# A two-layer tower on one core: 32-row score tiles, a three-product form of two convolutions, and four elementwise steps on GpSimd

## The chip, the cores and the metric

The kernel runs on one core of a Trainium2 chip. Its time is device microseconds from the start to the end of one execution, the median of three runs. One further execution was profiled; the stretches, waits and durations below come from that one.

## The reference, cut to what matters

The program has two layers. The first is a token encoder followed by an attention whose scores decay with distance; the second is a mixture of experts, a windowed attention and a routed feed-forward network. Only the first is touched here. For 128 images of 128 channels x 64 joints x 3 it computes

```
h = layernorm(x)                                  # over 64 x 3
h = relu(conv2d(h, conv1_w 128x128x5x3, pad 2,1)) # 3 columns in, 3 out
h = layernorm(h)
h = relu(conv2d(h, conv2_w 128x128x5x2, pad 2,0)) # 3 columns in, 2 out
h = layernorm(h)
h = relu(conv2d(h, conv3_w 256x128x5x2, pad 2,0)) # 2 columns in, 1 out
res = layernorm(concat halves); h = res @ out_w + out_b
# attention within each image: 128 tokens, 8 heads of 8, causal mask
x  = layernorm(h);  low = causal conv1d(x, 5 taps);  hid = layernorm(...)
q, k, v = hid @ wq, wk, wv;   scores = mask(q @ k.T)
p_ = softmax(scores);  dist = sqrt(clip((total - cumsum(p_)) * pos))
scores = scores * clip(exp(-gamma * dist));  p = softmax(scores)
h = h + (p @ v) @ out_w
```

## The kernel before

All of the first stage is in `token_attention_stage` (L142 to L810). It works on pairs of images: 64 pairs, one per body. Five engine blocks (SyncE, GpSimd, VectorE, ScalarE, TensorE) each run their own written-out list of steps, `body(t, par, live)`, once for each t, in order; `each_pair` (L51) unrolls the first bodies, loops over four at a time, and unrolls the last ones. `live(d)` marks a step that works in body t on pair t - d, so the list is a software pipeline, here 8 bodies deep. The engines meet only through semaphores: `after` (L35) waits for a step, `freed` (L88) for a reader of a PSUM bank or buffer. The order in each list is written out and each engine issues it strictly in order. TensorE's matmuls are f32; the trace shows each as two weight loads and two passes.

What the change and the steps of the prediction touch:

- Convolution 1 is three groups of five matmuls into `c1` (3 output columns of two images): L808 with the middle weights over 384 columns at the end of a body, L682 and L697 with the outer weights over 256 columns in the next. Convolution 2 is L750 and L783 into `c2`, 256 columns each. ScalarE's L592 and L661 add the bias and take the relu; VectorE's L409 to L443 (conv 1) and L524 to L544, L397 (conv 2) do the norms that follow, with two instructions each, one per image.
- Scores: L755 and L773 make keys and queries; ScalarE's L636 makes eight copies of the keys, each with one head's rows kept (`hm`); L799 is six matmuls with 64 rows (all heads of one image) and 512 columns, the two images on the two halves of the array; L800 and L802 add the mask; ScalarE's L665 copies the scores out.
- Softmax with distances, on 128 rows (two images of 64 queries) of 1536 numbers (8 heads x 64 keys for the lower 64 queries, 8 x 128 for the upper): VectorE takes the maximum (L379) and subtracts it (L384), ScalarE takes exp (L585), VectorE sums from the right (L405, a scan) and multiplies with the positions (L463); GpSimd divides by the total (L351, a half of 512 and one of 1024 elements); ScalarE takes ln and exp twice (L657, L561, L577); VectorE multiplies with the scores (L402), takes the maximum (L495) and subtracts it (L506); ScalarE takes exp (L619); TensorE transposes and multiplies with the values (L678, L693, L714, L736, L738); VectorE divides (L477 to L484).
- Norms: VectorE's L390 (xh, before the attention) and L469 (resn, after conv 3); GpSimd's L355 keeps a copy of h for the end.

## Time and profile before

| | us |
|---|---|
| median of three runs | 3093.07 (3090.16 to 3095.26) |
| the profiled execution | 3100.97 |
| its span, first to last instruction | 3099.1 |
| TensorE busy | 2917.6 (94%) |
| VectorE busy | 2531.7 (82%) |
| ScalarE busy | 1875.5 (61%) |
| GpSimd busy | 739.4 (24%) |

Busy shares are means over both stages, and a busy TensorE isn't one at its peak, since matmuls overlap. What a step of the first stage is worth is read from a stretch of its loop: from the busy times there, from who waits for whom, and from the distance of one group's start to the next. Granted clock is the share of TensorE's full clock that it was given in a stretch.

### The profile page before, as it was taken

How to read it: one execution, taken by the hardware profiler on the slowest of the kernel's cores; microseconds unless marked ns; L12 is line 12 of the kernel's file. 1: busy time of each engine (PE TensorE's matmuls, PEld its weight loads, DVE VectorE, ACT ScalarE, POOL GpSimd, SP SyncE). 2: the span in 40 equal slices, each digit the busy share in tenths (PEclk: the TensorE clock that was granted, in tenths of full speed). 3: DMA queues.
4: the chain of work that ended last, by engine and by line, in shares of the span. 5: the costliest groups of instructions: out<-in, count | busy, mean ns of one | idle time of the engine just before them, and what ended most of it. 6: DMA issues, size and time to landing. Idle time of an engine off the chain costs nothing. (4 is left out here: it accounts for less than half of the span.)

```text
span 3099.1 us, 69268 instructions
## 1 busy us (share of the span) xinstructions
PE 2917.6 (94%) x23056; PEld 2343.6 (76%) x23120; DVE 2531.7 (82%) x7846; ACT 1875.5 (61%) x4485; POOL 739.4 (24%) x1372
## 2 busy tenths in 40 slices
PE   5999999999999999999999997579999999999998
PEld 3778778778778778787787785468877778787786
DVE  3799899999999899999999987248877777777784
ACT  1565656655656656566566655257767776776674
POOL 0011011110110110110110111135544445454442
PEclk9999999999999999999999996569999999999998
DMA  2000000000000000000000000100000000000000
GB/s 85 9 9 7 9 9 6 9 9 6 9 9 6 9 8 7 9 7 9 9 7 9 9 1 1 37 1 10 15 14 14 13 12 13 13 13 11 13 14 17
DMA packets 51739, 36.83 MB, mean 12 GB/s; under 512 B 23574, under 2 KB 50456, under 8 KB 51352
## 3 DMA queue, kind: packets, MB, share of 16 engines
q1 hardware_dynamic: 51480, 33.40, 4.1%
q8 instruction: 160, 2.62, 0.3%
q14 instruction: 99, 0.81, 0.1%
HBM read 29.18 MB, written 4.19 MB: 11 GB/s over the span
## 5 line engine op out<-in xcount | busy, mean ns | idle before, releaser
L351 POOL TENSOR_TENSOR ta_Dd<-ta_Dd,ta_rT 128x512 f32<-128x512 f32 (+1 forms) x128 | 187.5, 1483 | 1711.1 <-DVE ta_Dd L463 1711.1
L808 PE MATMUL psum<-ta_cin,ta_w 128*128 128x384 f32 x640 | 223.7, 495 | 14.6 <-DVE ta_cin L513 10.5
L636 ACT ACTIVATE ta_KT<-psum,ta_hm 128x128 f32<-128x128 f32 x512 | 138.9, 382 | 145.9 <-PE psum L755 145.9
L405 DVE TENSOR_TENSOR_SCAN ta_R<-ta_cont,ta_E 128x1536 f32<-128x1536 f32 x64 | 214.9, 3357 | 0.6 <-ACT ta_E L585 0.6
L665 ACT ACTIVATE ta_Ss<-psum 128x1536 f32<-128x1536 f32 x64 | 92.8, 1450 | 185.7 <-PE psum L802 185.7
L808 PEld LDWEIGHTS psum<-ta_cin,ta_w 128*128 128x128 f32 x640 | 116.4, 190 | 98.1 <-DVE ta_cin L513 26.4
L799 PE MATMUL psum<-ta_KT,ta_QT 64*64 64x512 f32 x768 | 182.6, 609 | 0.8 <-ACT ta_QT L654 0.8
L402 DVE SCALAR_TENSOR_TENSOR ta_Dd<-ta_Dd,ta_Ss 128x1536 f32<-128x1536 f32 x64 | 112.5, 1758 | 75.4 <-ACT ta_Dd L577 75.4
L750 PE MATMUL psum<-ta_cin,ta_w 128*128 128x256 f32 x640 | 165.9, 410 | 3.6 <-DVE ta_cin L443 3.6
L727 PE MATMUL psum<-ta_cin,ta_w 128*128 128x128 f32 x1280 | 159.8, 279 | 0.0
L710 PE MATMUL psum<-ta_cin,ta_w 128*128 128x128 f32 x1280 | 155.6, 276 | 0.0
L1331 PE MATMUL psum<-ly_tokT,ly_w 128*128 128x256 f32 x512 | 147.3, 438 | 6.6 <-DVE ly_G L1059 5.9
L727 PEld LDWEIGHTS psum<-ta_cin,ta_w 128*128 128x128 f32 x1280 | 147.7, 190 | 4.3
L710 PEld LDWEIGHTS psum<-ta_cin,ta_w 128*128 128x128 f32 x1280 | 150.0, 193 | 0.3 <-DVE ta_cin L397 0.2
L783 PE MATMUL psum<-ta_cin,ta_w 128*128 128x256 f32 x640 | 149.8, 379 | 0.0
L682 PE MATMUL psum<-ta_cin,ta_w 128*128 128x256 f32 x640 | 149.5, 379 | 0.0
L697 PE MATMUL psum<-ta_cin,ta_w 128*128 128x256 f32 x640 | 149.4, 379 | 0.0
L750 PEld LDWEIGHTS psum<-ta_cin,ta_w 128*128 128x128 f32 x640 | 126.0, 205 | 23.5 <-DVE ta_cin L443 4.8
L1325 PE MATMUL psum<-ly_mw,ly_OR 128*128 128x64 f32 x1024 | 136.3, 292 | 4.6 <-DVE ly_OR L1042 4.6
L1340 PE MATMUL psum<-ly_w,ly_G 128*128 128x64 f32 x1024 | 139.0, 280 | 0.0
L1325 PEld LDWEIGHTS psum<-ly_mw,ly_OR 128*128 128x128 f32 x1024 | 133.8, 211 | 6.6 <-DVE ly_OR L1042 5.7
L983 POOL TENSOR_SCALAR ly_tok<-ly_hcur,ly_mv,ly_rstd 128x64 f32<-128x64 f32 x128 | 79.0, 627 | 246.2 <-ACT ly_rstd L1216 246.2
(291 smaller groups left out, 8165.9 us busy)
## 6 DMA issues: line engine op xcount, KB each, us to landing
ta_xin<-in_x_dram SPq DMA_DIRECT2D x64, 192.0 KB, 2.4
ly_wsel<-in_r_wr_dram SPq DMA_DIRECT2D x64, 129.0 KB, 2.1
out_dram<-ly_fin SPq DMA_DIRECT2D x128, 32.0 KB, 2.0
ta_w<-in_w_dram SPq DMA_DIRECT2D x1, 1280.0 KB
ta_w<-in_w_dram SPq DMA_DIRECT2D x1, 960.0 KB
ta_posg<-in_c_pos_dram SPq DMA_DIRECT2D x1, 768.0 KB
ta_cont<-in_c_cont_dram SPq DMA_DIRECT2D x1, 768.0 KB
ta_w<-in_w_dram SPq DMA_DIRECT2D x1, 640.0 KB
```

The costliest lines, as they stand in the source:

```text
L351: i = pool.tensor_tensor(e, e, spread(rT[:, (par - 4) % 2, 8 * k:8 * k + 8], n), ALU.mult)
L405: dve.tensor_tensor_scan(R[:, 0:SA][:, ::-1], cont[:, ::-1], E1[:, ::-1], 0.0, ALU.mult, ALU.add).then_inc(s["scanned"], 1)
L682: i = pe.matmul(c1[:, 1:3], w1[:, kh * 3 + 0], cin1[:, (par - 1) % 2, 0:2, :, kh:kh + J], start=False, stop=False)
L697: i = pe.matmul(c1[:, 0:2], w1[:, kh * 3 + 2], cin1[:, (par - 1) % 2, 1:3, :, kh:kh + J], start=False, stop=kh == 4)
L710: i = pe.matmul(c3[:, 0], w3[:, kh * 2 + kw, 0:128], cin3[:, (par - 2) % 2, kw, :, kh:kh + J], start=n == 0, stop=n == len(taps2) - 1)
L727: i = pe.matmul(c3[:, 1], w3[:, kh * 2 + kw, 128:256], cin3[:, (par - 2) % 2, kw, :, kh:kh + J], start=n == 0, stop=n == len(taps2) - 1)
L750: i = pe.matmul(c2, w2[:, kh * 2 + 0], cin2[:, (par - 1) % 2, 0:2, :, kh:kh + J], start=kh == 0, stop=False)
L783: i = pe.matmul(c2, w2[:, kh * 2 + 1], cin2[:, (par - 1) % 2, 1:3, :, kh:kh + J], start=False, stop=kh == 4)
L799: pe.matmul(bank[r], QT[r, HALF * k:HALF * k + HALF], KT[r, h0:h0 + 512 // n, 0:n], start=True, stop=False, skip_group_check=True)
L808: i = pe.matmul(c1, w1[:, kh * 3 + 1], cin1[:, par % 2, 0:3, :, kh:kh + J], start=kh == 0, stop=False)
L1325: i = pe.matmul(M1[:, 64 * k:64 * k + 64], OR[:, n // 2, n % 2, k].rearrange("p g t -> p (g t)"), mw[:, n // 2, n % 2], start=n == 0, stop ...
L1331: i = pe.matmul(psum[:, 2 + e // 2, 256 * (e % 2):256 * (e % 2) + 256], w1[:, e], tokT[:, (par - 3) % 2], start=True, stop=True)
```

## The change

- Convolution 1 and 2 in a form with three products. For two output columns that share weights, the sum of two weights times the middle input column is one product (`c1[:, 3]`, `c2[:, 2]`), and the other two use differences of input columns (`cd1`, `cd2`). GpSimd makes the differences, the weight sums `w1s` and `w2s` are made once. ScalarE copies the shared product out (`rc1`, `rc2`) and VectorE adds it to the two columns in PSUM (`sum1`, `sum2`) before the relu. Conv 1 goes from 15 matmuls with 4480 columns to 25 with 3840, conv 2 from 10 with 2560 to 15 with 1920.
- Scores in tiles of 32 rows (four heads of one image) with 256 columns: twelve matmuls instead of six, on four row groups; four key copies instead of eight.
- Both subtractions of the maximum and the norms xh and resn go from VectorE to GpSimd.
- All lists are in a new order, and the pipeline is 11 bodies deep; several small statistics have two buffers.
- The new order of VectorE in a body: statistics of the input, normed2 (input of conv 3), scaled0, sum1, statistics and norm of hid and of conv 1's output, scaled1, the scan, normed1 (input of conv 2), the last addition, distances (dist1), the clamp with the scores (s2), the division by the sums (reciprocals, the 16-element product, att), normed0 (input of conv 1), statistics of conv 3, h, maximum 1, statistics of h, sum2, maximum 2, statistics of conv 2 and scaled2. Of TensorE: low conv, values, conv 3 (with transposes between), output, keys, queries, probabilities times values, transposes, first part of conv 2, scores, projection, second part of conv 2, transposes, conv 1. GpSimd's order is that of the diff, and ScalarE's rstd3 stands behind its exp, hT, PT2 and V steps.

```diff
...
+w1s, w2s = sb("w1s", [128, 5, 128]), sb("w2s", [128, 5, 128])
...
+cd1, cd2 = sb("cd1", [128, 2, 2, 2, J + 4]), sb("cd2", [128, 2, 2, 2, J + 4])
+rc1, rc2 = sb("rc1", [128, 2, 2, J]), sb("rc2", [128, 2, 2, J])
...
-KT = sb("KT", [128, H0, T])
-hm = sb("hm", [128, H0])
+KT = sb("KT", [128, 4, T])
+hm = sb("hm", [128, 4])
...
-c1 = psum[:, 5, 0:384].rearrange("p (w g j) -> p w g j", w=3, g=2)
-c2 = psum[:, 6, 0:256].rearrange("p (w g j) -> p w g j", w=2, g=2)
+c1 = psum[:, 5].rearrange("p (w g j) -> p w g j", w=4, g=2)
+c2 = psum[:, 6, 0:384].rearrange("p (w g j) -> p w g j", w=3, g=2)
 c3 = psum[:, 7, 0:256].rearrange("p (h g j) -> p h g j", h=2, g=2)
+tiles = [(0, 0, 0, S0, 0, True), (1, 1, 0, S2, 0, True), (0, 1, 0, S1, 0, True), (1, 1, 2, S2, 256, False), (0, 1, 2, S1, 256, False), (1, 0, 0, S0, 256, False)]
...
+        w1v, w2v = w1[:].rearrange("p (h w) o -> p h w o", w=3), w2[:].rearrange("p (h w) o -> p h w o", w=2)
+        link(dve.tensor_tensor(w1s[:], w1v[:, :, 1], w1v[:, :, 2], ALU.add))
+        link(dve.tensor_tensor(w2s[:], w2v[:, :, 0], w2v[:, :, 1], ALU.add))
...
 @block.gpsimd
+    xh_n, normed3_n = counter(pool, "xh_n"), counter(pool, "normed3_n")
+        if live(3):
+            after(pool, s["res_turned"], t - 4)
+            counted(pool, normed3_n, ready, s["var3"], s["rstd3"])
+            for g in range(2):
+                i = pool.tensor_scalar(resn[:, (par - 3) % 2, g], y3[:, (par - 3) % 2, g].rearrange("p h j -> p (h j)"), mv[:, 3, (par - 3) % 2, g, 0:1], rstd[:, 3, (par - 3) % 2, g:g + 1],
+                                      ALU.subtract, ALU.mult)
+            i.then_inc(s["normed3"], 1)
         if live(4):
             after(pool, s["h_tok"], t - 3)
             pool.tensor_tensor(h_all[:, bass.ds(t - 4, 1)].rearrange("p u s d -> p (u s) d"), hcur[:, (par - 4) % 2], unit[:], ALU.mult).then_inc(s["h_kept"], 1)
+        if live(1):
+            after(pool, s["normed1"], t)
+            after(pool, s["conv2"], t - 2)
+            pool.tensor_tensor(cd2[:, (par - 1) % 2], cin2[:, (par - 1) % 2, 0:3:2], cin2[:, (par - 1) % 2, 1].unsqueeze(1).to_broadcast([128, 2, 2, J + 4]), ALU.subtract).then_inc(s["cd2"], 1)
+        if live(6):
+            after(pool, s["dist1"], t - 5)
+            after(pool, s["recip1"], t - 5)
+            for k, (e, n) in enumerate(zip(parts(Dd[:, (par - 6) % 2]), (HALF, T))):
+                i = pool.tensor_tensor(e, e, spread(rT[:, (par - 6) % 2, 8 * k:8 * k + 8], n), ALU.mult)
+            i.then_inc(s["d_ready"], 1)
+        if live(4):
+            after(pool, s["x_turned"], t - 4)
+            counted(pool, xh_n, ready, s["var4"], s["rstd4"])
+            for k in range(2):
+                i = pool.tensor_scalar(xh[:, k, 0:D], hcur[:, (par - 4) % 2, k], amv[:, (par - 4) % 2, k, 0:1], arstd[:, (par - 4) % 2, k:k + 1], ALU.subtract, ALU.mult)
+            i.then_inc(s["xh"], 1)
+        if live(0):
+            after(pool, s["normed0"], t + 1)
+            after(pool, s["conv1"], t - 1)
+            pool.tensor_tensor(cd1[:, par % 2], cin1[:, par % 2, 0:3:2], cin1[:, par % 2, 1].unsqueeze(1).to_broadcast([128, 2, 2, J + 4]), ALU.subtract).then_inc(s["cd1"], 1)
+        if live(5):
+            after(pool, s["max1"], t - 4)
+            after(pool, s["scanned"], t - 5)
+            for k, (x, e, n) in enumerate(zip(parts(Ss[:, (par - 5) % 2]), parts(E1[:]), (HALF, T))):
+                i = pool.tensor_tensor(e, x, spread(mx[:, (par - 5) % 2, 0, 8 * k:8 * k + 8], n), ALU.subtract)
+            i.then_inc(s["x1"], 1)
+        if live(7):
+            after(pool, s["max2"], t - 6)
+            for k, (e, n) in enumerate(zip(parts(Dd[:, (par - 7) % 2]), (HALF, T))):
+                i = pool.tensor_tensor(e, e, spread(mx[:, (par - 7) % 2, 1, 8 * k:8 * k + 8], n), ALU.subtract)
+            i.then_inc(s["x2"], 1)
+    each_pair(pool, 7, body, 4, 16)
...
 @block.vector
-            for k, (x, e, n) in enumerate(zip(parts(Ss[:, (par - 4) % 2]), parts(E1[:]), (HALF, T))):
-                i = dve.tensor_tensor(e, x, spread(mx[:, (par - 4) % 2, 0, 8 * k:8 * k + 8], n), ALU.subtract)
-            i.then_inc(s["x1"], 1)
...
-            for k in range(2):
-                i = dve.tensor_scalar(xh[:, k, 0:D], hcur[:, (par - 3) % 2, k], amv[:, (par - 3) % 2, k, 0:1], arstd[:, (par - 3) % 2, k:k + 1], ALU.subtract, ALU.mult)
-            i.then_inc(s["xh"], 1)
...
+        if live(1):
+            after(dve, s["rc1"], t)
+            dve.tensor_tensor(c1[:, 0:2], c1[:, 0:2], rc1[:, (par - 1) % 2].unsqueeze(1).to_broadcast([128, 2, 2, J]), ALU.add).then_inc(s["sum1"], 1)
...
+            after(dve, s["eff"], t - 6)
+            dve.scalar_tensor_tensor(out=Dd[:, (par - 7) % 2], in0=Dd[:, (par - 7) % 2], scalar=1e-5, in1=Ss[:, (par - 7) % 2], op0=ALU.max, op1=ALU.mult).then_inc(s["s2"], 1)
...
-            for g in range(2):
-                i = dve.tensor_scalar(resn[:, (par - 2) % 2, g], y3[:, (par - 2) % 2, g].rearrange("p h j -> p (h j)"), mv[:, 3, (par - 2) % 2, g, 0:1], rstd[:, 3, (par - 2) % 2, g:g + 1],
-                                      ALU.subtract, ALU.mult)
-            i.then_inc(s["normed3"], 1)
...
-        if live(5):
-            after(dve, s["max2"], t - 4)
-            for k, (e, n) in enumerate(zip(parts(Dd[:, (par - 5) % 2]), (HALF, T))):
-                i = dve.tensor_tensor(e, e, spread(mx[:, (par - 5) % 2, 1, 8 * k:8 * k + 8], n), ALU.subtract)
-            i.then_inc(s["x2"], 1)
...
+        if live(1):
+            after(dve, s["rc2"], t)
+            dve.tensor_tensor(c2[:, 0:2], c2[:, 0:2], rc2[:, (par - 1) % 2].unsqueeze(1).to_broadcast([128, 2, 2, J]), ALU.add).then_inc(s["sum2"], 1)
...
 @block.scalar
...
+        if live(1):
+            after(act, s["conv1"], t)
+            after(act, s["sum1"], t - 2)
+            act.activation(rc1[:, (par - 1) % 2], c1[:, 3], ACT.Copy).then_inc(s["rc1"], 1)
+        if live(1):
+            after(act, s["sum1"], t)
+            after(act, s["scaled1"], t - 2)
+            act.activation(y1[:, (par - 1) % 2], c1[:, 0:3], ACT.Relu, bias=bias[:, 0:1]).then_inc(s["act1"], 1)
...
+        if live(5):
+            after(act, s["k_done"], t - 4)
+            after(act, s["s_done"], t - 5)
+            for h in range(4):
+                i = act.activation(KT[:, h], S0[:, 0:T], ACT.Copy, scale=hm[:, h:h + 1])
+            i.then_inc(s["KT"], 1)
...
+        if live(1):
+            after(act, s["conv2"], t)
+            after(act, s["sum2"], t - 2)
+            act.activation(rc2[:, (par - 1) % 2], c2[:, 2], ACT.Copy).then_inc(s["rc2"], 1)
...
 @block.tensor
...
+                i = pe.matmul(c2[:, 2], w2s[:, kh], cin2[:, (par - 1) % 2, 1, :, kh:kh + J], start=kh == 0, stop=kh == 4, skip_group_check=True)
...
-            for bank, k, h0, n in ((S0, 0, 0, HALF), (S1, 1, 0, T), (S2, 1, 4, T)):
+            for n, (rows, k, h0, bank, at, first) in enumerate(tiles):
+                keys, heads = (T, 2) if k else (HALF, 4)
+                if n == 5:
+                    after(pe, s["s_low"], t - 4)
                 for g in range(2):
-                    r = slice(64 * g, 64 * g + 64)
-                    pe.matmul(bank[r], QT[r, HALF * k:HALF * k + HALF], KT[r, h0:h0 + 512 // n, 0:n], start=True, stop=False, skip_group_check=True)
+                    r = slice(64 * g + 32 * rows, 64 * g + 32 * rows + 32)
+                    i = pe.matmul(bank[64 * g:64 * g + 64, at:at + 256], QT[r, HALF * k:HALF * k + HALF], KT[r, h0:h0 + heads, 0:keys], start=first, stop=False, skip_group_check=True)
+                if n == 0:
+                    i.then_inc(s["s_low"], 1)
...
+        if live(1):
+            after(pe, s["cd2"], t)
+            for kh in range(5):
+                for w in range(2):
+                    i = pe.matmul(c2[:, w], w2[:, kh * 2 + w], cd2[:, (par - 1) % 2, w, :, kh:kh + J], start=False, stop=kh == 4, skip_group_check=True)
+            i.then_inc(s["conv2"], 1)
...
+                pe.matmul(c1[:, 1:3], w1[:, kh * 3], cin1[:, par % 2, 0:2, :, kh:kh + J], start=kh == 0, stop=False, skip_group_check=True)
+                i = pe.matmul(c1[:, 2], w1[:, kh * 3 + 1], cin1[:, par % 2, 2, :, kh:kh + J], start=False, stop=False, skip_group_check=True)
...
+        if live(0):
+            after(pe, s["cd1"], t + 1)
+            for kh in range(5):
+                pe.matmul(c1[:, 3], w1s[:, kh], cin1[:, par % 2, 1, :, kh:kh + J], start=False, stop=kh == 4, skip_group_check=True)
+                pe.matmul(c1[:, 0], w1[:, kh * 3 + 1], cd1[:, par % 2, 0, :, kh:kh + J], start=False, stop=kh == 4, skip_group_check=True)
+                i = pe.matmul(c1[:, 1], w1[:, kh * 3 + 2], cd1[:, par % 2, 1, :, kh:kh + J], start=False, stop=kh == 4, skip_group_check=True)
+            i.then_inc(s["conv1"], 1)
+    each_pair(pe, 11, body, 4, 16)
...
-r["c_hm"] = (np.arange(128)[:, None] % D // DK == np.arange(H0)[None]).astype(np.float32)
+r["c_hm"] = (np.arange(128)[:, None] % 32 // DK == np.arange(4)[None]).astype(np.float32)
```

## Rows read from the trace of the kernel before

**Rows 1.** Stretches: span, busy us (instructions) of PE, PEld, DVE, ACT, POOL; clock, DMA

```profile
35.40:229.00 193.60, 186.17 (x1244) 144.20 (x1250) 145.22 (x385) 90.78 (x238) 17.26 (x15) 0.99 0.04 10
...
286.80:317.00 30.20, 30.04 (x212) 23.97 (x214) 27.71 (x73) 17.54 (x41) 3.34 (x3) 0.94 0.03 8
...
812.80:928.40 115.60, 114.38 (x848) 90.85 (x849) 105.85 (x252) 70.53 (x164) 13.38 (x12) 1.00 0.03 8
...
1835.60:1978.00 142.40, 113.27 (x666) 90.20 (x667) 91.06 (x166) 70.19 (x129) 13.31 (x12) 0.69 0.00 1
```

**Rows 2.** Waits, 500 to 1500 us: who waited for whom, total us, times, longest

```profile
DVE ta_Dd L402 <- ACT ta_Dd L577: 46.2, 35, 2.1
...
DVE ta_rT L461 <- ACT ta_Pp L619: 16.9, 34, 0.5
...
PE psum L802 <- issue: 5.4, 34, 0.2
```

**Rows 3.** Timeline of PE, one body: start us, us, line, operation, out<-in, shapes, count

```profile
986.85 3.48 PE L808 MATMUL psum<-ta_cin,ta_w 128*128 128x384 f32 x10
990.17 0.60 PE L678 MATMUL psum<-ident,ta_Pp 128*128 128x128 f32 x4
990.61 2.34 PE L682 MATMUL psum<-ta_cin,ta_w 128*128 128x256 f32 x10
...
995.82 2.40 PE L710 MATMUL psum<-ta_cin,ta_w 128*128 128x128 f32 x20
...
1012.28 2.79 PE L799 MATMUL psum<-ta_KT,ta_QT 64*64 64x512 f32 x12
1015.24 0.38 PE L802 MATMUL psum<-ta_maskh,ta_identb 128*128 128x256 bf16 x2 [0.16 <-issue]
```

**Rows 4.** Timeline of DVE and of POOL around GpSimd's rescale, same columns

```profile
1004.75 1.71 DVE L463 TENSOR_TENSOR ta_Dd<-ta_R,ta_posg 128x1536 f32<-128x1536 f32 x1
1006.38 1.32 DVE L469 TENSOR_SCALAR ta_resn<-ta_y,ta_mv_t,ta_rstd_t 128x128 f32<-128x128 f32 x2
...
1008.18 1.33 DVE L480 TENSOR_TENSOR ta_rs<-ta_rs,ta_rowm 128x16 f32<-128x16 f32 x1
...
1006.54 2.93 POOL L351 TENSOR_TENSOR ta_Dd<-ta_Dd,ta_rT 128x512 f32<-128x512 f32 x2 [25.51 <-DVE ta_Dd L463]
1009.44 0.45 POOL L355 TENSOR_TENSOR h_all<-ta_hcur,ta_unit 128x128 f32 x1
```

**Rows 5.** Timeline of DVE, the half body before that

```profile
985.74 0.76 DVE L513 SCALAR_TENSOR_TENSOR ta_cin<-ta_s,ta_rstd_t,ta_ln 128x192 f32<-128x192 f32 x2
...
991.13 1.83 DVE L384 TENSOR_TENSOR ta_E<-ta_Ss,ta_mx 128x512 f32<-128x512 f32 x2
992.88 0.53 DVE L390 TENSOR_SCALAR ta_xh<-ta_hcur,ta_amv,ta_arstd 128x64 f32<-128x64 f32 x2
...
994.98 1.76 DVE L402 SCALAR_TENSOR_TENSOR ta_Dd<-ta_Dd,ta_Ss 128x1536 f32<-128x1536 f32 x1 [1.05 <-ACT ta_Dd L577]
996.68 3.36 DVE L405 TENSOR_TENSOR_SCAN ta_R<-ta_cont,ta_E 128x1536 f32<-128x1536 f32 x1
```

**Rows 6.** DVE groups by shape, 2300 to 3000 us: busy us, mean ns, idle before

```profile
L1042 DVE TENSOR_TENSOR ly_OR<-psum,ly_orot 128x256 f32<-128x256 f32 x174 | 61.8, 418 | 1.5 <-PE psum L1297 0.4
```

**Rows 7.** Timeline of DVE and POOL in the second stage, a tensor_tensor on POOL

```profile
2505.21 1.45 DVE L1138 TENSOR_TENSOR ly_rt<-ly_qkv,ly_rope 128x48 f32<-128x48 f32 x8
...
2505.42 0.71 POOL L995 TENSOR_TENSOR ly_weff<-ly_wsel,ly_ws 128x258 f32<-128x258 f32 x1 [1.92 <-ACT ly_H L1236]
```

**Rows 8.** The same, two tensor_scalars on POOL

```profile
2515.76 1.24 POOL L983 TENSOR_SCALAR ly_tok<-ly_hcur,ly_mv,ly_rstd 128x64 f32<-128x64 f32 x2 [3.24 <-ACT ly_rstd L1216]
...
2515.84 0.20 DVE L1080 TENSOR_TENSOR ly_qkv<-ly_rt 128x48 f32<-128x48 f32 x1
2515.96 0.20 DVE L1081 TENSOR_TENSOR ly_qkv<-ly_rt 128x48 f32<-128x48 f32 x1
```

## What I predicted, before anything was run

> **What bounds the kernel now.** Read the stretches first. The program has two stages; the diff touches only the first (token convolutions and distance attention), which runs from about 35 to 1978 us. In four undisturbed bodies of its loop TensorE is busy 114.4 of 115.6 us, VectorE 105.9, ScalarE 70.5, GpSimd 13.4 [rows 1]: a body (one pair of images) takes 28.9 us and TensorE fills it. The waits agree: between 500 and 1500 us TensorE's longest listed wait is its own issue at the mask product, 5.4 us in 34 bodies, while VectorE waits for ScalarE at two places, 46.2 us in 35 and 16.9 us in 34 [rows 2], 1.8 us a body in the mean. So TensorE sets the period, and VectorE is the next in line with little to spare. The edges 35.4, 229.0 and 1835.6 are the starts of the first product of conv 1 in bodies 0, 8 and 63: (1835.6 - 229.0) / 55 = 29.2 us a body in the mean. The 0.3 over a clean body are loop ends and short drops of the clock: the body at 286.8 ran with a granted clock of 0.94 and took 30.2 [rows 1]. The drain after body 63 takes 142 us.
>
> **TensorE: what the change takes off it.** In the timeline an f32 matmul is two passes, so x10 is five matmuls. From its start to the next group's, L808's 10 passes of 384 columns take 990.17 - 986.85 = 3.32 us (0.33 each); the row gives 3.48, so its tail is 0.16. With the same tail off, 10 passes of 256 columns take 2.34 - 0.16 = 2.18 (0.218 each), 20 of 128 columns 2.40 - 0.16 = 2.24 (0.112 each) [rows 3].
> Conv 1 is now 3.32 + 2 x 2.18 = 7.68 us a body. After: 10 passes of 256 and 40 of 128 columns, 2.18 + 40 x 0.112 = 6.66. Saved 1.0. Conv 2 is 20 passes of 256 columns, 4.36; after, 30 of 128, 3.36. Saved 1.0. The smaller products cost nothing extra by these rows, since a 128-column pass costs half of a 256-column one.
> Scores: 12 passes of 512 columns, which run two at a time on the two 64-row halves. The group lasts 2.79 us with its tail; 2.95 to the next group [rows 3]; six steps of about 0.43. After: 24 passes of 256 columns on four 32-row groups. If four run at a time, six steps of 0.218, 1.3 us: saved 1.3. If still two at a time, twelve steps of 0.218: saved 0. The row of before shows pairs of tiles that differ in rows and in columns; none shows two that share the columns. I take four at a time, since the existing pairs already run side by side, and keep both ends.
> Sum: 28.9 - 1.0 - 1.0 - 1.3 = 25.6 us a body for TensorE, 26.9 if the row groups don't overlap.
>
> **VectorE: its own work.** Of the 28.9 us some 1.6 are the waits of the clean body's two places (1.1 and 0.5), and two more stalls stand in the rows around 1006 us. The norm of res takes 1.32 for two instructions, where the two of xh, with half the elements, take 0.53, and a product of only 16 elements takes 1.33 [rows 4, 5]. Both overlap GpSimd's rescale of the distances (1006.54 to 1009.47); the product ends at 1009.51, just behind it. I put these stalls at 0.7 and 1.2. That leaves 28.9 - 1.6 - 1.9 = 25.4 of work. Taken away: the two subtractions of the maximum (1.83 each with tail, 1.75 to the next start, 3.5 together), the norm xh (0.44), the norm of res (0.55) [rows 4, 5]: 4.5. Added: two sums of 128x256 out of PSUM; the nearest row is 418 ns with tail [rows 6], so 0.8 together (between 0.7 and 1.0). New own work: 25.4 - 4.5 + 0.8 = 21.7 us.
>
> **GpSimd: what it takes on, and whom it stops.** Now 2.93 for the rescale and 0.45 for the copy of h [rows 4]. Added: two subtractions of the same shapes (2 x 2.93), two differences of 272 elements (nearest row 0.71 for 258 [rows 7]; between 0.45 and 1.08, I take 0.75 each), four tensor_scalars (1.24 for two of 64 elements [rows 8]; 2.5 for four). Together 13.2 us a body: it fits in any period here, so GpSimd itself doesn't bind.
> But the stalls above show its price. A VectorE instruction with two SBUF inputs, or the tensor_scalar of the norm, does not run beside a GpSimd tensor_tensor: it waits for the instruction that is under way. The second stage shows the same: eight products of 48 elements take 1.45 us beside GpSimd's tensor_tensor of 0.71 [rows 7]. A GpSimd tensor_scalar doesn't block so: beside L983 VectorE's sums of 48 elements start 0.12 apart and take 0.20 each [rows 8], by which eight would take 1.0. So of the 13.2 us the tensor_tensors count, 3 x 2.93 + 2 x 0.75 + 0.45 = 10.7.
> The Trainium skill (GPSIMD Engine Reference, § 8 Key points) speaks against the move: GpSimd shares SBUF interfaces with VectorE, with contention where VectorE has two SBUF inputs, and elementwise work is about twice as fast on VectorE. Here the trace agrees on the first (1.33 us for 16 elements), and on the second by less (2.93 against 1.83).
> Which VectorE instructions are exposed? The scan (3.36), the clamp with the scores (1.76), the distances (1.71) and six pairs of scalar_tensor_tensor (0.76 for one such pair) [rows 4, 5]: some 11 of the 21.7 us. I walked one body in the new program order. After the distances VectorE goes straight on to the clamp, so GpSimd's rescale starts behind it; h's copy holds the distances up by 0.45; the 16-element product waits for the rest of the 512-element half (0.65), conv 1's normed input for the 1024-element half (1.9). At the end of the body GpSimd's second subtraction stands beside the two scaled2 instructions, and each waits for one half (0.5 and 1.9). Sum 5.4. What runs beside reductions, statistics and PSUM reads stops nobody: that is where the first subtraction and most differences fall. VectorE's period: 21.7 + 5.4 = 27.1, over TensorE's 25.6.
>
> **What else moves.** ScalarE makes four key copies instead of eight and two copies of 128x128 more: less work on an engine busy 17.6 of 28.9, off the path. GpSimd's queue waits at its head for rstd3, behind it the differences for conv 2, the rescale, xh and the differences for conv 1; TensorE waits for three of these. In the walk rstd3 comes about 9 us into the body and conv 2's second part is reached at about 16, so that wait is covered; xh is late by some 0.5 to 1, which TensorE can spare now (25.6 against 27.1). The pipeline is 11 bodies deep instead of 8. The first eight bodies are as good as full of TensorE work (186.2 of 193.6 us busy [rows 1]), and work is conserved, so thin bodies at the start cost little; the drain has three more bodies, each with less in it. I take 0 for both ends, give or take 20 us. The two weight sums ahead of the loop cost some 1.5 us once (640 elements each, by the 1.71 for 1536).
>
> **The sum.** After: 27.1 + 0.3 for loop ends, and 0.2 for ends that meet badly: 27.6 a body. 64 x (29.2 - 27.6) = 102 us, less 1.5. The profiled execution takes 3101.0 us in all (span 3099.1); it gives 3000.5. The median of the runs is 7.9 lower, 3093.07, so the forecast is 2993.
>
> **The rivals.**
> A. TensorE stays the bound. If GpSimd's instructions fall beside reductions and PSUM reads and cost VectorE under 4 us, the period is 25.6 + 0.3 and some waits, 26.3: 64 x 2.9 = 186, so 2906. For it: VectorE's unexposed 10.7 us are as long as GpSimd's tensor_tensors. Against: scaled2 and conv 1's input stand right behind them in the order.
> B. The 32-row groups don't run four at a time. TensorE needs 26.9, and with VectorE at 27.1 the two meet badly more often: 28.2, so 64 x 1.0 = 64 us and about 3028. The same time results if the stalls come to 6 instead of 5.4. The Trainium skill (TensorEngine Tiling, Gotcha 1: PSUM Pressure) says that different row tiles can't write one PSUM bank at the same time. The new order alternates banks between the two row groups, so by that rule it holds only as long as the tiles keep step; no run here shows it.
> C. Slower: GpSimd holds VectorE up nearly all the time. If the whole 10.7 us stand in VectorE's way, its period is 21.7 + 10.7 = 32.4, with 0.3 at the loop ends 32.7: 64 x 3.5 = 224 us more, 3317. It decides from 29.2 - 0.3 - 21.7 = 7.2 us of stalls on. For it: the scan and the two long products leave few gaps, and what is delayed on GpSimd moves into the next two-input stretch. Against: half of VectorE's time is not exposed, and its queue has room of 2 us at the wait for conv 1's sum.
> D. The change does little: stalls of about 7 us eat all that TensorE gave, within 6 us of 3093.
>
> **Chances.** Forecast 0.45, A 0.20, B 0.15, C 0.15, D 0.05. So faster by over 0.2% (about what a measurement of this kernel can tell from no change) 0.80, the same 0.05, slower 0.15. The range takes in A, the forecast and B, with the 20 us of the ends and 0.9 us a body beyond B: 2900 to 3085; left out are C, D and a little below A.
>
> **What would show it.** Conv 1's and conv 2's groups at 6.66 and 3.36 us and 24 score passes in about 1.3 us show the TensorE part right. VectorE near 27 us a body, with two-input instructions of over 1 us that end with a GpSimd instruction, shows the rest; a TensorE that is over 97% busy in the loop would speak for A. Wrong would be: score passes in twelve steps, a stage that ends later than 1978 us, or GpSimd's differences for conv 2 coming after TensorE is ready for them in every body.

## The result, and the profile after

The changed kernel takes 3004.03 us (median of four runs, 2998.87 to 3009.59) where the kernel before takes 3094.16 beside it: a ratio of 0.971 [0.9688, 0.9732]. The forecast was 2993 with a range of 2900 to 3085. The profiled execution took 3001.5 us, against 3000.5 in the sum. The total is met; the question is whether for the reasons given.

Stretches of the kernel after, with the columns of [rows 1]. Bodies 0 to 10 come first, then one clean body, then the bodies up to the start of body 63, then the drain of the stage:

```profile
36.70:286.10 249.40, 228.88 (x2050) 212.08 (x2058) 175.84 (x478) 112.57 (x295) 113.80 (x97) 0.92 0.04 11
286.10:311.50 25.40, 25.24 (x257) 23.67 (x257) 24.00 (x57) 17.16 (x40) 16.51 (x13) 1.00 0.04 10
311.50:1709.50 1398.00, 1366.09 (x12956) 1270.73 (x13006) 1286.64 (x2909) 874.93 (x1989) 854.95 (x664) 0.94 0.03 8
1709.50:1881.40 171.90, 138.75 (x1000) 117.94 (x1003) 107.08 (x198) 94.01 (x171) 87.22 (x59) 0.67 0.00 1
```

From body 11 to body 63 a body takes (1709.5 - 286.1) / 52 = 27.37 us; before, the same bodies took 29.2, in this stretch:

```profile
317.00:1835.60 1518.60, 1501.55 (x11027) 1192.57 (x11078) 1382.47 (x3278) 916.99 (x2132) 173.99 (x156) 0.99 0.03 8
```

Bodies 0 to 63 are 127.4 us shorter (1672.8 against 1800.2), the drain is 29.4 longer (171.9 against 142.5), the second stage 2.7 shorter, the loop starts 1.3 later: 99.4 us of span.

The forecast had 27.6 a body, set by VectorE. The waits of TensorE between 500 and 1500 us (who waited for whom, total us, times, longest; compare [rows 2]) show that it hardly waits for another engine. "Issue" is time in which nothing that the profile shows held it; L722 is the first product of a body, and its 10 waits come once in each turn of the loop, which has four bodies:

```profile
PE psum L722 <- issue: 18.1, 10, 2.1
PE psum L814 <- issue: 5.7, 36, 0.2
PE psum L785 <- POOL ta_resn L360: 3.4, 7, 0.6
```

TensorE is busy for 98% of the third stretch and waits for GpSimd 3.4 us in 7 of some 36 bodies. What is new is the clock: 0.94, where the loop before had 0.99. One body in three pieces (same columns as the stretches):

```profile
665.80:684.40 18.60, 18.60 (x188) 17.76 (x187) 17.46 (x44) 12.36 (x28) 9.73 (x8) 1.00 0.04 11
684.40:687.80 3.40, 3.40 (x22) 2.99 (x25) 3.30 (x6) 1.76 (x8) 3.40 (x3) 0.51 0.02 5
687.80:692.75 4.95, 4.79 (x56) 4.22 (x50) 4.46 (x10) 3.01 (x4) 3.48 (x4) 0.99 0.00 0
```

In the middle piece TensorE runs at 1.2 instead of 2.4 GHz. Below, "pv" is the product of probabilities and values, L777 and L779. Its timeline there (start us, us, line, operation, count), with the same groups of the clean body first:

```profile
304.57 0.42 PE L785 MATMUL psum<-ident,ta_resn 128*128 128x128 f32 x2
304.82 0.38 PE L791 MATMUL psum<-ident,ta_att 128*128 128x128 f32 x2
305.04 1.28 PE L797 MATMUL psum<-ta_cin,ta_w2s 128*128 128x128 f32 x10
306.25 1.52 PE L809 MATMUL psum<-ta_KT,ta_QT 32*64 32x256 f32 x24
308.54 2.45 PE L826 MATMUL psum<-ta_cd,ta_w 128*128 128x128 f32 x20
...
681.55 1.08 PE L777 MATMUL psum<-ta_VL,ta_PTL 128*128 128x36 f32 x8
682.46 1.94 PE L779 MATMUL psum<-ta_V,ta_PTH 128*128 128x18 f32 x16
684.25 0.50 PE L785 MATMUL psum<-ident,ta_resn 128*128 128x128 f32 x2
684.55 0.63 PE L791 MATMUL psum<-ident,ta_att 128*128 128x128 f32 x2
684.97 2.34 PE L797 MATMUL psum<-ta_cin,ta_w2s 128*128 128x128 f32 x10
```

L797 takes 2.34 us instead of 1.28, and this body 26.95 instead of 25.36. The clock fell just behind pv. Over bodies 11 to 63 the record of the granted clock has 1.2 GHz for 170.6 us in 43 stretches; before, for 27.3 us in 8. This body lost 1.59 us to 3.4 us of it. With half of such time lost, an estimate, that is 85.3 / 52 = 1.64 us a body, against 0.26. So 27.37 is a clean body of 25.36, 1.64 of clock, and about 0.4 at loop ends.

VectorE's groups between 500 and 1500 us (count, busy us, mean ns of one, idle before them) show the stalls of the forecast. The last two rows are groups of the shapes of the first two. In the trace L423 meets no instruction of GpSimd, and L476 runs beside GpSimd's tensor_scalar for the norm of res (L360) all 72 times without being held:

```profile
L575 DVE SCALAR_TENSOR_TENSOR ta_s<-ta_y,ta_mv_t,ta_ln 128x128 f32<-128x128 f32 x74 | 96.5, 1342 | 1.3
L515 DVE SCALAR_TENSOR_TENSOR ta_cin<-ta_s,ta_rstd_t,ta_ln 128x192 f32<-128x192 f32 x72 | 67.3, 973 | 1.2
L494 DVE SCALAR_TENSOR_TENSOR ta_Dd<-ta_Dd,ta_Ss 128x1536 f32<-128x1536 f32 x36 | 80.0, 2223 | 0.0
L491 DVE TENSOR_TENSOR ta_Dd<-ta_R,ta_posg 128x1536 f32<-128x1536 f32 x36 | 65.8, 1828 | 0.0
...
L503 DVE TENSOR_TENSOR ta_rs<-ta_rs,ta_rowm 128x16 f32<-128x16 f32 x36 | 16.8, 467 | 1.3
...
L423 DVE SCALAR_TENSOR_TENSOR ta_cin<-ta_s,ta_rstd_t,ta_ln 128x128 f32<-128x128 f32 x74 | 21.6, 334 | 0.0
...
L476 DVE SCALAR_TENSOR_TENSOR ta_cin<-ta_s,ta_rstd_t,ta_ln 128x192 f32<-128x192 f32 x72 | 27.5, 421 | 10.3 <-issue 10.0
```

Two scaled2 instructions lose 2 x (1.34 - 0.33) = 2.0 us, conv 1's two inputs 2 x (0.97 - 0.42) = 1.1, the clamp 2.22 - 1.76 = 0.5, the 16-element product some 0.3, the distances 0.1 [rows 4, 5]: 4.0 us a body.

GpSimd is held up as well. Its two differences in the body above, of the same size, beside VectorE's distances and clamp and away from them:

```profile
682.51 2.28 POOL L369 TENSOR_TENSOR ta_cd<-ta_cin 128x272 f32<-128x272 f32 x1
690.52 0.76 POOL L385 TENSOR_TENSOR ta_cd<-ta_cin 128x272 f32<-128x272 f32 x1
```

### The profile page after: what moved, and what is told of

It reads as the page before. It is cut to its first block and busy times, and to the rows that moved or that the text cites. A ratio compares the mean times of both kernels' runs of the same rounds, so it can differ in the third digit from the quotient of the medians.

```text
span 2999.7 us, 75874 instructions
## 1 busy us (share of the span) xinstructions
PE 2782.0 (93%) x25744; PEld 2464.9 (82%) x25808; DVE 2429.2 (81%) x7464; ACT 1843.9 (61%) x4357; POOL 1599.7 (53%) x2012
## 5 line engine op out<-in xcount | busy, mean ns | idle before, releaser
L360 POOL TENSOR_SCALAR ta_resn<-ta_y,ta_mv_t,ta_rstd_t 128x128 f32<-128x128 f32 x128 | 151.0, 1188 | 564.2 <-ACT ta_rstd_t L637 564.2
L390 POOL TENSOR_TENSOR ta_E<-ta_Ss,ta_mx 128x512 f32<-128x512 f32 (+1 forms) x128 | 185.5, 1471 | 127.0 <-DVE ta_mx L540 127.0
L844 PE MATMUL psum<-ta_cin,ta_w 128*128 128x256 f32 x640 | 193.8, 384 | 10.9 <-DVE ta_cin L515 10.9
L395 POOL TENSOR_TENSOR ta_Dd<-ta_Dd,ta_mx 128x512 f32<-128x512 f32 (+1 forms) x128 | 188.3, 1492 | 12.2 <-DVE ta_mx L559 12.2
L737 PEld LDWEIGHTS psum<-ta_cin,ta_w 128*128 128x128 f32 x1280 | 157.4, 201 | 6.8 <-DVE ta_cin L423 2.7
L826 PE MATMUL psum<-ta_cd,ta_w 128*128 128x128 f32 x1280 | 158.4, 278 | 0.0
L575 DVE SCALAR_TENSOR_TENSOR ta_s<-ta_y,ta_mv_t,ta_ln 128x128 f32<-128x128 f32 x128 | 155.8, 1256 | 2.3
L826 PEld LDWEIGHTS psum<-ta_cd,ta_w 128*128 128x128 f32 x1280 | 149.9, 193 | 0.0
L751 PEld LDWEIGHTS psum<-ta_cin,ta_w 128*128 128x128 f32 x1280 | 147.9, 191 | 0.0
L779 PE MATMUL psum<-ta_V,ta_PTH 128*128 128x18 f32 x1024 | 140.6, 282 | 0.0
L540 DVE TENSOR_REDUCE ta_mx<-ta_Ss 128x8 f32<-128x512 f32 (+1 forms) x128 | 115.8, 946 | 26.8 <-ACT ta_Ss L684 26.5
L845 PEld LDWEIGHTS psum<-ta_cin,ta_w 128*128 128x128 f32 x640 | 122.0, 191 | 18.7
```

Source lines behind the costliest of these rows:

```text
L360: i = pool.tensor_scalar(resn[:, (par - 3) % 2, g], y3[:, (par - 3) % 2, g].rearrange("p h j -> p (h j)"), mv[:, 3, (par - 3) % 2, g, 0:1] ...
L390: i = pool.tensor_tensor(e, x, spread(mx[:, (par - 5) % 2, 0, 8 * k:8 * k + 8], n), ALU.subtract)
L395: i = pool.tensor_tensor(e, e, spread(mx[:, (par - 7) % 2, 1, 8 * k:8 * k + 8], n), ALU.subtract)
L575: i = dve.scalar_tensor_tensor(out=s2[:, :, g], in0=y2[:, (par - 1) % 2][:, :, g], scalar=mv[:, 2, (par - 1) % 2, g, 0:1], in1=ln1[:, 0], ...
L737: i = pe.matmul(c3[:, 0], w3[:, kh * 2 + kw, 0:128], cin3[:, (par - 2) % 2, kw, :, kh:kh + J], start=n == 0, stop=n == len(taps2) - 1)
L751: i = pe.matmul(c3[:, 1], w3[:, kh * 2 + kw, 128:256], cin3[:, (par - 2) % 2, kw, :, kh:kh + J], start=n == 0, stop=n == len(taps2) - 1)
```

## The experiments

Theory 1, formed from these rows: TensorE is the bound, at its own speed plus half-clock stretches that belong to pv and what stands around it. Theory 2 is the forecast: VectorE's period is the bound. All runs in one table: the median, the ratio to the kernel before, the starts of conv 1 in bodies 11 and 63, the mean body between these, the shortest of them, and the us (and number) of stretches at 1.2 GHz there. The last column is how many of those begin within 3 us of the end of pv, before or after it.

| run | us | ratio | 11 to 63 | body | shortest | 1.2 GHz | at pv |
|---|---|---|---|---|---|---|---|
| before | 3094.16 | 1 | 317.0 to 1835.6 | 29.20 | 28.74 | 27.3 (8) | 8 |
| after | 3004.03 | 0.971 [0.9688, 0.9732] | 286.1 to 1709.5 | 27.37 | 25.36 | 170.6 (43) | 38 |
| e1 | 2993.62 | 0.9669 [0.9652, 0.9685] | 277.7 to 1701.2 | 27.38 | 25.36 | 139.9 (35) | 28 |
| e2 | 2979.86 | 0.962 [0.9604, 0.9636] | 275.4 to 1701.1 | 27.42 | 25.36 | 184.2 (48) | 42 |
| e3 | 3033.06 | 0.9799 [0.9783, 0.9815] | 289.5 to 1739.9 | 27.89 | 25.77 | 194.4 (55) | 46 |
| e4 | 3254.22 | 1.0517 [1.0499, 1.0535] | 326.6 to 1982.0 | 31.84 | 31.23 | 235.5 (52) | 52 |
| e5 | 3131.37 | 1.0104 [1.0084, 1.0123] | 286.1 to 1837.9 | 29.84 | 28.35 | 215.0 (45) | 35 |
| e6 | 3137.33 | 1.0134 [1.0112, 1.0155] | 284.4 to 1829.8 | 29.72 | 28.34 | 201.3 (43) | 34 |
| e7 | 3115.08 | 1.0075 [1.0051, 1.01] | 292.0 to 1815.1 | 29.29 | 26.63 | 249.1 (54) | 43 |
| e8 | 3072.12 | 0.9916 [0.9897, 0.9934] | 283.0 to 1818.1 | 29.52 | 26.31 | 283.3 (60) | 49 |
| e9 | 2958.08 | 0.9561 [0.9547, 0.9575] | 285.4 to 1678.9 | 26.80 | 25.97 | 58.0 (11) | 0 |
| e10 | 2947.95 | 0.953 [0.9516, 0.9544] | 284.3 to 1652.6 | 26.31 | 25.97 | 13.6 (4) | 0 |
| e11 | 2948.36 | 0.9528 [0.9511, 0.9546] | 279.7 to 1649.4 | 26.34 | 25.96 | 17.1 (3) | 0 |
| e12 | 3095.53 | 1.0001 [0.9986, 1.0015] | 283.4 to 1774.5 | 28.68 | 28.00 | 143.3 (36) | 0 |

**Is VectorE the bound?** The first run takes its largest stall away (e2), the second gives it more work (e3).

```diff
-i = pool.tensor_tensor(e, e, spread(mx[:, (par - 7) % 2, 1, 8 * k:8 * k + 8], n), ALU.subtract)
+i = pool.tensor_tensor(e[:, :, 0:1], e[:, :, 0:1], spread(mx[:, (par - 7) % 2, 1, 8 * k:8 * k + 8], 1), ALU.subtract)
```

> The changed kernel with GpSimd's second subtraction of the maximum cut from 1536 to 16 elements of a partition, the first of each group; the rest of the scores goes into the exponential without it, so part of the softmax is left out. This takes about 2.9 us off GpSimd in each body, just the instructions beside which VectorE's two scaled2 instructions wait. Theory 1 (TensorE and its half-clock stretches): VectorE gains about 2 us a body which nobody waits for, 2985 to 3005. Theory 2 (VectorE is the bound): its period falls by 2.0 to 2.4 us until TensorE's 25.6 binds, so about 1.5 us x 64 less, near 2908.

```diff
 i.then_inc(s["max1"], 1)
+after(dve, s["pad"], t - 5)
+dve.tensor_reduce(spare[:], parts(Ss[:, (par - 5) % 2])[1], AX_X, ALU.max).then_inc(s["pad"], 1)
```

> The changed kernel with one more VectorE instruction in each body: a second maximum over the same 1024 elements of a partition, written to a spare place, 1.21 us by the row of the first one. It reads one SBUF input and doesn't touch GpSimd's work. Theory 1 (TensorE is the bound): VectorE was busy 25.2 of 27.4 us a body, so with 26.4 it still fits; 0 to 0.4 us a body, 3004 to 3030. Theory 2 (VectorE is the bound): 1.2 us x 64 = 77 more, 3081.

In e2 the scaled2 row falls to its undisturbed duration (same columns as VectorE's groups above):

```profile
L575 DVE SCALAR_TENSOR_TENSOR ta_s<-ta_y,ta_mv_t,ta_ln 128x128 f32<-128x128 f32 x72 | 22.1, 349 | 1.3
```

VectorE gains 2 x (1.34 - 0.35) = 2.0 us a body, and the body stays at 27.42. The median is 24 us lower all the same; in the profiled run body 11 starts 10.7 us earlier, so that much of it lies at the start of the loop. Theory 2 falls for the body of the loop. In e3 the body grows by 0.52, over the 0.4 that theory 1 allowed and far under 1.2. Most of its bodies take 27.3 us: less 1.21, that is 26.1 for VectorE by itself, under the mean of 27.37 but not by much.

**Does TensorE's own work count?** Undoing one part at a time: the score tiles (e7) and conv 1 (e8).

```diff
-for n, (rows, k, h0, bank, at, first) in enumerate(tiles):
...
+for bank, k, h0, n in ((S0, 0, 0, HALF), (S1, 1, 0, T), (S2, 1, 4, T)):
+    for g in range(2):
+        r = slice(64 * g, 64 * g + 64)
+        pe.matmul(bank[r], QT[r, HALF * k:HALF * k + HALF], KT[r, h0:h0 + 512 // n, 0:n], start=True, stop=False, skip_group_check=True)
```

> The changed kernel with the score tiles of before: eight masked key copies, 12 passes of 512 columns on two 64-row halves instead of 24 of 256 on four 32-row groups. Theory 1 (TensorE binds, and the four row groups run side by side): 1.3 us a body come back, 83 us, 3087. Theory 2 (VectorE binds at 27.1): TensorE has 1.5 us to spare, 3004 to 3015. Theory 3 (the row groups don't run side by side and nothing was won): 3004 within 6. If the 32-row tiles were what the half-clock stretches follow, these would be about as rare as in the kernel before, and the time near 3004 for that reason.

```diff
-pe.matmul(c1[:, 1:3], w1[:, kh * 3], cin1[:, par % 2, 0:2, :, kh:kh + J], start=kh == 0, stop=False, skip_group_check=True)
...
+i = pe.matmul(c1[:, 0:3], w1[:, kh * 3 + 1], cin1[:, par % 2, 0:3, :, kh:kh + J], start=kh == 0, stop=False, skip_group_check=True)
...
+pe.matmul(c1[:, 1:3], w1[:, kh * 3], cin1[:, par % 2, 0:2, :, kh:kh + J], start=False, stop=False, skip_group_check=True)
+i = pe.matmul(c1[:, 0:2], w1[:, kh * 3 + 2], cin1[:, par % 2, 1:3, :, kh:kh + J], start=False, stop=kh == 4, skip_group_check=True)
```

> The changed kernel with conv 1 in its old form: fifteen products of 384 and 256 columns, no difference on GpSimd, no copy on ScalarE, no sum on VectorE for it. Theory 1 (TensorE binds): 1.0 us a body more, 64, so 3068, less where thinner stretches of sparse work are no longer met. Theory 2 (VectorE binds): it loses a sum of 0.41 and a GpSimd instruction of 0.75 that can stand in its way, so 0.4 to 1.2 us a body less, 2930 to 2980.

The shortest body grows from 25.36 to 26.63 (1.27; forecast of the gain 1.3) and to 26.31 (0.95; forecast 1.0). TensorE's terms are right, the four row groups do run side by side, and the loop follows TensorE: bodies 11 to 63 take 99.7 and 111.7 us longer. Some 66 and 49 of that are the longer bodies, and about half of the added time at 1.2 GHz (249.1 and 283.3 us instead of 170.6) is the rest. In the medians 111 and 68 us more were measured, where 83 and 64 were expected. That e8 comes so near is chance: its second stage, whose code is the same, ran 43.7 us shorter (1056.5 against 1100.2), which these runs don't explain. So neither the 32-row tiles nor conv 1's small products bring the stretches.

**Where do the half-clock stretches come from?** Four moves of pv: conv 2's middle products ahead of it (e1), pv late in the kernel before (e4), pv between the halves of conv 3 (e5), and that with conv 2's middle products moved too (e6).

```diff
 q
+conv 2, middle tap
 pv
 transposes of res, of att
-conv 2, middle tap
```

> The changed kernel with one step of TensorE's order moved: the five middle-tap products of conv 2 (128 columns) run ahead of pv instead of behind the transposes of att. Nothing else differs. Theory 1 (TensorE is the bound in the changed kernel, and its half-clock stretches follow the 4.5 us in which output, keys, queries, pv and two pairs of transposes stand one behind the other): the run of sparse products is cut into about 1.1 and 3.4 us, so clearly fewer stretches than the 43 of the loop; each costs about 1.6 us, so 2920 if nearly all go, about 2960 if half go. Theory 2 (VectorE's period of 27.1 us is the bound, as forecast): TensorE's order changes nothing, 3004 within 6.

```diff
 conv 3, second half
-pv
 transposes of hid
 conv 2, first half; k; output; v; q
+pv
 transposes of res
```

> The kernel before with one step of TensorE's order moved: pv runs behind output, values and queries instead of between the second half of conv 3 and the transposes of hid, so that keys, output, values, queries, pv and the transposes of res stand one behind the other for about 4.9 us, much as in the changed kernel. Theory 1 (such a run is what the half-clock stretches follow): from 9 stretches in the loop to 30 or more, and 0.7 to 1.4 us a body, 3140 to 3180. Theory 2 (the stretches come from the smaller products of the new convolutions and scores, or from a TensorE that is fuller): none of that is in this kernel, 3093 within 8.

```diff
 low
+third transposes of P
 v
 conv 3, first half
-third transposes of P
+pv
 transposes of hid
 conv 3, second half
 output; k; q
-pv
```

> The changed kernel with pv between the two halves of conv 3 (2.2 us of 128-column products on either side). For that the third group of transposes of P stands ahead of v on TensorE, and its copy out of PSUM ahead of the copy of hid on ScalarE. Theory 1 (pv next to other sparse products is what the half-clock stretches follow): most of the 43 stretches of the loop go, the body falls from 27.4 to about 26.0, so 64 x 1.4 less, 2915; with half of them gone 2960. Theory 2 (VectorE and its waits for GpSimd bind as soon as TensorE gets faster): a period of 26.5 to 27.1, 2950 to 2990, with few stretches. Theory 3 (a TensorE that is 97% busy drops its clock anyway, wherever pv stands): 3004 within 15, with about as many stretches.

> The same, and the five middle-tap products of conv 2 moved up between the queries and the transposes of res, so that output, keys and queries (1.1 us) no longer stand next to the transposes. Theory 1: as few stretches as the kernel with pv in conv 3 or fewer, 2900 to 2920. Theory 2: the same time as that one within 6. Theory 3: 3004 within 15.

In time all four missed what theory 1 wanted. Where the clock falls, they agree: 28 of 35, 52 of 52, 35 of 45 and 34 of 43 stretches begin within 3 us of pv's end, wherever pv stands. In e5 their number, 45, fits its theory 3 (the clock falls anyway, wherever pv stands), and their place doesn't. e5, stretches and timeline of TensorE:

```profile
727.70:743.50 15.80, 14.98 (x151) 14.21 (x151) 15.28 (x38) 7.86 (x14) 6.11 (x5) 1.00 0.05 13
743.50:746.90 3.40, 3.40 (x18) 3.40 (x18) 1.03 (x3) 2.48 (x9) 1.03 (x2) 0.50 0.00 0
746.90:756.60 9.70, 8.81 (x90) 7.56 (x90) 7.97 (x18) 6.52 (x18) 7.81 (x8) 1.00 0.01 2
```

```profile
740.88 1.05 PE L750 MATMUL psum<-ta_VL,ta_PTL 128*128 128x36 f32 x8 [0.82 <-ACT ta_PTH L615]
741.77 2.00 PE L752 MATMUL psum<-ta_V,ta_PTH 128*128 128x18 f32 x16
743.61 0.67 PE L758 MATMUL psum<-ident,ta_hidn 128*128 128x128 f32 x2
744.07 3.76 PE L762 MATMUL psum<-ta_cin,ta_w 128*128 128x128 f32 x20
```

pv now has 128-column products on both sides, and still the clock falls behind it; the second half of conv 3 takes 3.76 instead of 2.40. So sparse neighbours (theory 1 as I had put it) aren't needed, and what the five kernels have in common is pv. Nor does it take a TensorE without any pause: here it waited 0.82 us directly ahead of pv. The place still counts for something, since e4 went from 8 stretches to 52 with the same pv. That e4 to e6 are slower than their parents has a second cause in the waits, 500 to 1500 us. e4, then e5:

```profile
DVE ta_rs L477 <- PE psum L773: 103.2, 32, 4.4
```

```profile
ACT ta_hT L621 <- PE psum L758: 144.1, 34, 6.8
DVE ta_cin L476 <- issue: 99.6, 34, 5.6
...
DVE h_all L483 <- PE psum L768: 44.1, 33, 2.5
```

In e4 VectorE waits 3.2 us a body for the later pv; in e5 pv pushes the transposes of hid back, ScalarE waits for them, by program order with the exponential for conv 1's norm behind that in its queue, and VectorE loses 2.9 and 1.3 us a body. e4 is therefore clean on the number of stretches (8 to 52) and not on the price. e1 has fewer stretches and gains nothing a body: conv 2's middle products, moved up, wait for their input (11.8 us in 14 bodies).

**pv itself.** e9 leaves pv where the change has it and makes its passes wide: each product writes its columns again into the places of the heads behind it, which then overwrite them. The result is the same.

```diff
-pe.matmul(O[:, h:h + 2].rearrange("p h g e -> p (h g e)"), PTL[:, h // 2], VL[:, (par - 9) % 4, h // 2].rearrange("p s e -> p (s e)"), start=True, stop=True)
+pe.matmul(Y[:, 18 * h:18 * h + 108].rearrange("p (r n) -> p r n", r=3), PTL[:, h // 2], VL[:, (par - 9) % 4, h // 2].rearrange("p s e -> p (s e)").unsqueeze(1).to_broadcast([128, 3, 36]), start=True, stop=True)
...
-i = pe.matmul(O[:, H0 + h].rearrange("p g e -> p (g e)"), PTH[:, h], V9[:, (par - 9) % 4, :, h], start=True, stop=True)
+i = pe.matmul(Y[:, 18 * (H0 + h):18 * (H0 + h) + 108].rearrange("p (r g e) -> p r g e", r=6, g=2), PTH[:, h], V9[:, (par - 9) % 4, :, h].unsqueeze(1).to_broadcast([128, 6, 2, DK + 1]), start=True, stop=True)
```

> The changed kernel with pv's twelve products made 108 columns wide instead of 36 and 18: each head's columns are written again into the places of the heads behind it, which those then overwrite, so the result and the order stay. A 128-column pass costs 0.112 us and so does an 18-column one, so it should cost TensorE nothing by itself. Theory 1, as the four moves of pv so far leave it (the half-clock stretches follow pv wherever it stands, because its passes are nearly empty of columns): the stretches behind pv go, from 43 to under 15; the body falls from 27.4 to 25.9 to 26.4, 2905 to 2945. Theory 2 (the stretches follow the order or how full TensorE is): 3004 within 10.

The timeline of TensorE and the stretches of one body of e9:

```profile
698.60 1.14 PE L777 MATMUL psum<-ta_VL,ta_PTL 128*128 128x108 f32 x8
699.58 1.95 PE L779 MATMUL psum<-ta_V,ta_PTH 128*128 128x108 f32 x16
701.90 0.44 PE L785 MATMUL psum<-ident,ta_resn 128*128 128x128 f32 x2 [0.37 <-POOL ta_resn L360]
702.17 0.38 PE L791 MATMUL psum<-ident,ta_att 128*128 128x128 f32 x2
```

```profile
682.90:701.30 18.40, 18.40 (x186) 17.56 (x184) 17.88 (x45) 12.30 (x28) 9.75 (x7) 1.00 0.04 12
701.30:704.70 3.40, 3.03 (x37) 2.45 (x39) 3.31 (x7) 1.76 (x8) 3.40 (x4) 1.00 0.02 5
704.70:708.80 4.10, 4.10 (x41) 3.62 (x34) 3.93 (x9) 3.08 (x3) 4.10 (x5) 1.00 0.00 0
```

pv's high heads take 1.95 us with 108 columns and took 1.94 with 18. Not one stretch is left behind pv; the 11 that remain stand 10 to 11 us after conv 1's start, behind the 1.7 us for which TensorE waits at a loop end. 46 us less than the change, 2958.08. Theory 2 of e9 (order, fullness) falls. The 0.37 us for which TensorE now waits behind pv isn't what keeps the clock up: in e11 below conv 2's products follow pv without a wait, and no stretch begins there either. Its timeline:

```profile
716.95 1.14 PE L777 MATMUL psum<-ta_VL,ta_PTL 128*128 128x108 f32 x8
717.93 1.95 PE L779 MATMUL psum<-ta_V,ta_PTH 128*128 128x108 f32 x16
719.72 1.29 PE L785 MATMUL psum<-ta_cin,ta_w2s 128*128 128x128 f32 x10
```

From pv's start to the next group's it is 2.77 us here and 2.70 with the narrow passes (681.55 to 684.25), so the width costs 0.07 us a body. But the typical body is now 25.98, not 25.36: something else has come up.

**What binds then.** e10 has eight bodies in a turn of the loop, e11 moves conv 2's middle products between pv and the transposes of res, e12 adds two of e3's maxima to e11.

```diff
-each_pair(pe, 11, body, 4, 16)
+each_pair(pe, 11, body, 8, 16)
```

> The same with eight bodies in a turn of the first stage's loop instead of four. At each loop end TensorE waits 1.8 us for its own issue, 10 times in 36 bodies. Theory 1: half of these go, 0.2 to 0.25 us a body (13 to 16 us), and what half-clock stretches follow the loop ends go with them, up to 0.4 a body more; 10 to 40 us under the kernel with pv made wide alone. Theory 2 (the wait grows with the code that is fetched at a loop end): the same as that one within 6, or slower.

```diff
 pv
+conv 2, middle tap
 transposes of res, of att
-conv 2, middle tap
```

> The kernel with pv made wide and eight bodies in a turn, and the five middle-tap products of conv 2 moved up between pv and the transposes of res, which waited for GpSimd's norm of res in 33 of the bodies looked at (13.9 us in all). Theory 1 (TensorE is the bound, so what it waits for is lost): the wait is covered, the clean body falls from 25.98 to 25.4 to 25.6, and with 64 x 0.4 to 0.6 the time to 2910 to 2925. Theory 2 (VectorE or GpSimd sets the 25.98): the wait comes back somewhere else on TensorE, 2948 within 6.

> The same kernel with two more maxima over 1024 elements on VectorE in each body (2 x 1.21 us), to measure the period that VectorE needs by itself, now that TensorE's stretches at half clock behind pv are gone. If VectorE needs about 25.0 (its busy time in the kernel with pv made wide, 465.5 of 500 us at 26.8 a body): a clean body of 27.2 to 27.6, about 3030. If it needs the 27.1 of the forecast: 29.5, 3160. If under 23: TensorE still binds, and the clean body stays under 25.6.

e10 takes 10.1 us off: stage 1 ends 25.2 us earlier (1816.1 against 1841.3), but the second stage, whose code is the same, takes 15.6 longer, with 186 us at 1.2 GHz from the end of stage 1 on, instead of 150; why is open. In e11 the wait for the norm of res is gone and another stands in its place, as its theory 2 had it. Waits of e11, 500 to 1500 us, and its stretch:

```profile
PE psum L838 <- POOL ta_xh L380: 11.3, 33, 0.4
PE psum L722 <- issue: 9.9, 5, 2.2
...
DVE ta_cin L476 <- issue: 7.2, 4, 3.0
```

```profile
279.70:1649.40 1369.70, 1334.76 (x13211) 1234.71 (x13262) 1310.98 (x2965) 890.34 (x2030) 905.97 (x677) 0.99 0.03 9
```

VectorE is busy 96% and waits for nothing but at loop ends; TensorE waits in 33 bodies for a norm that GpSimd makes behind VectorE. In e12 the typical body is 28.5 (most are between 28.0 and 28.8): less 2 x 1.21, 26.1, between the 25.0 and the 27.1 that had been put up for it. The 2.4 us of work added to VectorE lengthened the typical body of 26.0 by 2.5. So VectorE, stalls and all, needs 26.0 to 26.1 us a body. That is the bound of e9 to e11, and in the change as it was made it lies under TensorE's 27.37.

Stretches at 1.2 GHz come back in e12 at another place: 36, none behind pv, 9.7 to 12.5 us after conv 1's start, around which TensorE waits for conv 3's input (500 to 1500 us):

```profile
PE psum L741 <- DVE ta_cin L424: 46.7, 31, 1.6
```

## Why the prediction came out as it did

- **TensorE's work, 25.6: right.** A clean body takes 25.36. Conv 1 runs from 665.80 to 672.97 with one group of transposes (0.44) in it, 6.7 us; conv 2's groups 1.21 and 2.29 to the next start, 3.5 against 3.36; the 24 score passes 1.5 against 1.3.
- **VectorE's own work, 21.7: right within 0.3.** 26.0 less 4.0 of stalls is 22.0 (the stalls are those of the change, the 26.0 is from e9 to e12); the two sums out of PSUM take 0.42 and 0.41 [rows 6].
- **Stalls of 5.4: the mechanism right, the size not.** They stand where the walk put them, but come to 4.0: conv 1's input 1.1 instead of 1.9, scaled2 2.0 instead of 2.4, product and distances 0.4 instead of 1.1, and 0.5 at the clamp, which the walk had free. The walk laid out one body; GpSimd's place against VectorE moves from body to body, and GpSimd waits too: its difference for conv 2 (L369) takes 2.28 us in the 29 of 36 bodies in which it stands beside VectorE's distances and clamp, and 0.76 in the other 7, as the same one for conv 1 (L385) does. GpSimd is busy 871 / 52 = 16.8 us a body instead of the 13.2.
- **The step that failed: "VectorE's period: 27.1, over TensorE's 25.6", with 0.3 for loop ends and short clock drops.** VectorE needs 26.0. TensorE has 25.36 of work, but loses 1.64 to the clock and 0.4 at loop ends. I took the 0.3 over from the loop before, as if a shorter body had no clock of its own. Two errors, 1.1 too much for VectorE and 1.7 too little for what TensorE loses, met at 27.6 against 27.37: the total came out by luck, not by the mechanism.
- **Ends, 0: within the 20 us left open, in the sum only.** The drain is 29.4 us longer; bodies 0 to 10 are 32.2 shorter, where 11 x 1.6 = 18 was in the sum. Together the ends are about 15 us longer than the sum had them.
- **GpSimd's queue behind rstd3: as walked.** GpSimd waits 320 us in 36 bodies there, 8.9 each, and TensorE hardly notices.
- **The rivals.** A had the bound (TensorE, 97.7% busy in the loop, its sign; stalls of 4.0) and not the price: 26.3 a body came only with pv widened (e10). B, C and D didn't happen.

The Trainium skill (GPSIMD Engine Reference, § 8 Key points) has contention between GpSimd and a VectorE instruction with two SBUF inputs; e2 agrees, with 1.34 us against 0.35 for the same instruction. The Trainium skill (TensorE: Matmul & The Clock Gate, § Why this matters for your kernels) would avoid drops of throughput by leaving no idle gaps between matmuls. No such gap stands ahead of the drop shown (TensorE is busy 18.60 of 18.60 us there), nor in the 10 us before 35 of the 38 drops at pv, so here the measurement decides: an engine without idle gaps can lose its clock.

## What to carry to other kernels

Read the granted clock beside the busy share for each stage, and look at what the engine did just before it fell: a busy TensorE isn't one at full speed, and a clock term taken over from the old loop doesn't belong to the new one. Matmuls that take no less time for having few columns (1.94 us with 18, 1.95 with 108) can be widened with columns that are overwritten, here for 0.07 us a body. When two engines are within 2 us of each other, measure each one's period by adding work to it, since a total that fits can hide two errors.

## What the runs showed of the hardware that I had not expected

- The granted clock fell to 1.2 GHz behind 24 full-depth f32 passes of 36 and 18 columns on a TensorE that waited for nothing: 38 of 43 stretches. With 108 columns in the same passes, which took 1.95 instead of 1.94 us, none of 11 stood there. The kernel before has the same pv and only 8 stretches in 52 bodies; why the new loop meets them so much more often isn't settled by these runs.
- GpSimd and VectorE hold each other up in both directions: 1.34 instead of 0.35 us for VectorE's scaled2 beside a tensor_tensor of GpSimd (e2 took that one away), 2.28 instead of 0.76 for GpSimd's difference of 272 elements beside VectorE's distances and clamp. GpSimd's tensor_scalar for the norm of res held up none of the 72 two-input instructions of L476 beside it: 0.42 us each.
- Four 32-row products run side by side even where two of them share the columns: 24 passes of 256 columns in 1.5 us, and 1.27 us lost when two 64-row halves do the work instead. Each of the two that share columns wrote to a bank of its own; both in one bank wasn't tried. The tiles of the two images, on other columns, do write one bank at the same time, each into its own 64 partitions: in both kernels such a pair starts 7 ns apart and lasts some 0.4 to 0.6 us.
